# Beginning of a cross-attention and feed-forward kernel: Wq loaded first, K and V products spread over the first block

**Profiler page.** One profiled execution on the slowest core, in us unless ns is written; L12 is line 12 of the kernel. 1 busy time (PEld: TensorE's weight loads), 2 busy tenths in 40 slices (PEclk: granted clock), 3 DMA queues, 4 the chain that ended last, 5 costly groups with the idle time before them and its releaser, 6 DMA issues.

```text
span 1047.2 us, 19009 instructions
## 1 busy us (share of the span) xinstructions
PE 1022.3 (98%) x5796; PEld 818.2 (78%) x5796; DVE 733.0 (70%) x2073; ACT 580.3 (55%) x1616; POOL 653.8 (62%) x584
## 2 busy tenths in 40 slices
PE   8889999999999889999999999999999999999998
PEld 7567777777777668888888888888888888888887
DVE  6668788788787887566696656678656769555554
ACT  3678888889898844443544443355344454434331
POOL 2475666565678669657497667476755659575630
PEclk9979999999999999999999999999999999999999
DMA  9102223222343143211155121127221215222102
GB/s 340 40 25 76 84 85 82 81 90 70 100 122 102 64 143 128 81 61 41 41 159 164 41 92 58 54 70 228 68 71 52 60 41 174 88 61 62 41 21 81
DMA packets 77970, 92.69 MB, mean 89 GB/s; under 512 B 5296, under 2 KB 42672, under 8 KB 77872
## 3 DMA queue, kind: packets, MB, share of 16 engines
q1 hardware_dynamic: 77440, 91.51, 27.4%
q10 hardware_dynamic: 432, 0.01, 0.0%
HBM read 74.72 MB, written 16.78 MB: 87 GB/s over the span
## 4 chain that ended last, share of the span: by engine, by line
PE 87%; DVE 6%; ACT 4%; issue 2%; DMA 1%; SPq 0%; DVEq 0%; ACTq 0%
PE bank L589 26%; PE bank L591 25%; PE bank L590 25%; PE bank L647 4%; ACT sc L876 3%; PE bank L636 3%; PE bank L615 2%; PE bank L656 2%; DVE sc L1229 1%; DMA wq_raw<-in_wqT 1%; PE bank L664 1%; ACT pT L869 1%; DVE xn L1106 1%; DVE xT_lo L1118 1%; DVE xT_hi L1111 0%
## 5 line engine op out<-in xcount | busy, mean ns | idle before, releaser
L1282 DVE TENSOR_TENSOR res<-bank,res 128x512 f32<-128x512 f32 x256 | 175.5, 688 | 156.7 <-PE bank L591 153.7
L1439 POOL TENSOR_TENSOR sc<-sc,row_inv 128x512 f32<-128x512 f32 x128 | 140.0, 1096 | 122.5 <-DVE row_inv L1218 122.3
L961 ACT ACTIVATE part<-bank,b_col 128x512 f32<-128x512 f32 x128 | 88.1, 688 | 205.4 <-PE bank L591 205.2
L876 ACT ACTIVATE sc<-sc,neg_max 128x128 f32<-128x128 f32 x512 | 198.2, 392 | 6.0 <-DVE neg_max L1229 5.9
L589 PE MATMUL bank<-w_hi,h_lo 128*128 128x512 f32 x512 | 199.6, 390 | 0.2
L591 PE MATMUL bank<-w_hi,h_hi 128*128 128x512 f32 x512 | 199.4, 389 | 0.0
L590 PE MATMUL bank<-w_lo,h_hi 128*128 128x512 f32 x512 | 199.2, 389 | 0.0
L589 PE MATMUL bank<-op_hi,a_lo 128*128 128x512 f32 x448 | 176.8, 395 | 0.9 <-ACT part L961 0.9
L591 PE MATMUL bank<-op_hi,a_hi 128*128 128x512 f32 x448 | 174.6, 390 | 0.0
L590 PE MATMUL bank<-op_lo,a_hi 128*128 128x512 f32 x448 | 174.4, 389 | 0.0
L975 ACT ACTIVATE h_hi<-part 128x512 fp32r<-128x512 f32 x128 | 81.0, 633 | 141.5 <-DVE part L1259 138.8
(11 more groups left out here) (81 smaller groups left out, 1862.8 us busy)
## 6 DMA issues: line engine op xcount, KB each, us to landing
a_raw<-in_w SPq DMA_DIRECT2D x64, 256.0 KB, 3.1
w_raw<-in_w SPq DMA_DIRECT2D x32, 512.0 KB, 3.5
xn<-in_x SPq DMA_DIRECT2D x32, 256.0 KB, 2.6
res<-in_x SPq DMA_DIRECT2D x32, 256.0 KB, 2.6
x_between<-res SPq DMA_DIRECT2D x32, 256.0 KB, 2.1
xn<-x_between SPq DMA_DIRECT2D x32, 256.0 KB, 3.5
res<-x_between SPq DMA_DIRECT2D x32, 256.0 KB, 3.9
out<-res SPq DMA_DIRECT2D x32, 256.0 KB, 2.6
```

Source lines behind the costliest of these rows:

```text
L876: last = act.activation(sc[:, n, t, :], sc[:, n, t, :], ACT.Exp, bias=neg_max[:, n, t:t + 1], scale=-1.0, accum_out=row_sum[:, n, t:t + 1])
L961: act.activation(part[k][:], UP_BANK[X][:, :], ACT.Relu if k == 3 else ACT.Identity, bias=b1_col[:, m:m + 1]).then_inc(lifted, 1)
L1282: dve.tensor_tensor(res_of(t), ACC_BANK[t % 4][:, :], res_of(t), ALU.add).then_inc(added, 1)
L1439: pool.tensor_tensor(sc[:, n], sc[:, n], row_inv[:, n, :].unsqueeze(2).to_broadcast([P, 4, KEYS]), ALU.mult).then_inc(scaled, 1)
```

**Timings so far.**

- median of 3 runs: 1045.93 us (1044.58 to 1046.82)
- the profiled execution, own time: 1048.94 us
- its span: 1047.2 us
- TensorE busy: 1022.3 us (98%)
- VectorE busy: 733.0 us (70%)
- ScalarE busy: 580.3 us (55%)
- GpSimd busy: 653.8 us (62%)
- mean granted TensorE clock: 0.993

**Reference program.**

```python
x = x + xattn(layernorm(x), ctx, ctx, mask, Wq, bq, Wk, bk, Wv, bv, Wo, bo)
x = x + ffn(layernorm(x), W1, b1, W2, b2)

# xattn: 16 heads of 32; x is (2, 2048, 512), ctx is (2, 128, 512), all float32
q = heads(x_normed @ Wq.T + bq)
k = heads(ctx @ Wk.T + bk)
v = heads(ctx @ Wv.T + bv)
scores = einsum('bhqd,bhkd->bhqk', q, k) / sqrt(32)
scores = where(mask == 0, -1e9, scores)
out = einsum('bhqk,bhkd->bhqd', softmax(scores), v) @ Wo.T + bo
# ffn: relu(h @ W1 + b1) @ W2 + b2, 512 -> 2048 -> 512
```

**Modification.** Wq is loaded right after the first x tiles, in four pieces with a semaphore each, and ScalarE and VectorE split all of it (GpSimd split the last quarter before). The first q runs its products with the high part of x first, and those with the low part at the end. Of K only product 0 stands ahead of the first q; K products 1 to 3 and both V products are spread over slots 0 to 14 of block 0. Only the first quarter of Wk's columns is loaded early; the rest, and Wv, are loaded after the next x tiles. The PSUM banks of x, K and V, and the place of wk_raw, are changed to fit.

```diff
-KV_SLOTS = {0: "k", 1: "v"}
+KV_STEPS = {0: ("k", 1, 0, 4), 3: ("k", 2, 0, 4), 4: ("v", 0, 0, 2), 5: ("v", 0, 2, 4), 9: ("k", 3, 0, 4),
+            10: ("v", 1, 0, 2), 14: ("v", 1, 2, 4)}
...
-        X_BANK, K_BANK, V_BANK = JOB_BANK + RING_BANK, bank[0:2] + RING_BANK, RING_BANK
+        X_BANK, K_BANK, V_BANK = RING_BANK + S_BANK[1:3], [bank[0], bank[4], bank[7], bank[6]], [bank[7], bank[7]]
...
 (SyncE)
+            for k in range(KC):
+                sp.dma_start(wq_raw[:, k, :], wqT[k * P:(k + 1) * P, :]).then_inc(in_wq[k], 16)
             sp.dma_start(ctx_raw[:], rows(ctxT)).then_inc(in_k, 16)
-            sp.dma_start(wk_raw[:], rows(wkT)).then_inc(in_k, 16)
-            sp.dma_start(wq_raw[:], rows(wqT)).then_inc(in_wq, 16)
+            sp.dma_start(wk_raw[:, :, :P], rows(wkT)[:, :, :P]).then_inc(in_k, 16)
             sp.dma_start(mask_sb[:, 0], mask_v[0, 0]).then_inc(in_mask[0], 16)
-            sp.dma_start(wv_raw[:], rows(wvT)).then_inc(in_v, 16)
-            sp.dma_start(bv_row[:], bv.to_broadcast([P, D])).then_inc(in_bv, 16)
 
             for t in range(TILES):
                 sp.wait_ge(x_done, t + 1)
                 sp.dma_start(xn[:, t, :], x_v[1, 0, t]).then_inc(in_x[t], 16)
+            sp.dma_start(wk_raw[:, :, P:], rows(wkT)[:, :, P:]).then_inc(in_wk, 16)
+            sp.dma_start(wv_raw[:], rows(wvT)).then_inc(in_v, 16)
+            sp.dma_start(bv_row[:], bv.to_broadcast([P, D])).then_inc(in_bv, 16)
...
 (TensorE)
+            def k_product(c):
+
+                pe.wait_ge(in_k if c == 0 else in_wk, 32 if c == 0 else 16)
+                if c == 2:
+                    pe.wait_ge(q_out, 2)
+                elif c == 3:
+                    pe.wait_ge(q_out, 3)
...
+            def v_steps(b, k0, k1):
+
+                if k0 == 0 and b == 0:
+                    pe.wait_ge(in_v, 16)
+                    pe.wait_ge(k_ready, 3)
+                elif k0 == 0:
+                    pe.wait_ge(q_out, 4)
+                for k in range(k0, k1):
...
+            def first_q(dst):
+
+                tok = slice(0, P)
+                pe.wait_ge(x_hi_done, TILES)
+                for k in range(KC):
+                    pe.wait_ge(wq_ready, k + 1)
+                    pe.matmul(dst[:, :], wq_hi[:, k, tok], xT_hi[0][:, k, :], start=(k == 0), stop=False)
+                    pe.matmul(dst[:, :], wq_lo[:, k, tok], xT_hi[0][:, k, :], start=False, stop=False)
+                pe.wait_ge(x_out, TILES)
+                for k in range(KC):
+                    last = pe.matmul(dst[:, :], wq_hi[:, k, tok], xT_lo[0][:, k, :], start=False, stop=(k == KC - 1))
+                last.then_inc(job_done, 1)
...
             for t in range(TILES):
                 x_turn(X_BANK[t], t, t + 1)
-            pe.wait_ge(in_k, 32)
             k_product(0)
-            k_product(1)
-            pe.wait_ge(x_out, TILES)
-            k_product(2)
-            pe.wait_ge(wq_ready, KC - 1)
-            pe.wait_ge(wq_split, 2)
-            job_steps(JOB_BANK[0], "q0", 0, 0, KC)
-            pe.wait_ge(k_ready, 2)
+            first_q(JOB_BANK[0])
+            pe.wait_ge(k_ready, 1)
...
+                    if blk.first and (kind, k0) == ("q0", 0):
+                        pe.wait_ge(k_ready, GROUPS)
+                    if blk.first and (kind, which, k0) == ("q", 3, 0):
+                        pe.wait_ge(v_ready, 1)
+                    if blk.b == 1 and blk.prev().first and (kind, which, k0) == ("q", 1, 0):
+                        pe.wait_ge(v_ready, B)
...
-                        if blk.first and c == 1:
-                            pe.wait_ge(k_ready, GROUPS)
+                        if blk.first and c > 0:
+                            pe.wait_ge(k_ready, c + 1)
                         scores(blk, c)
                     projections(blk, u)
-                    if blk.first and KV_SLOTS.get(u) == "k":
-                        k_product(3)
-                    if blk.first and KV_SLOTS.get(u) == "v":
-                        pe.wait_ge(in_v, 16)
-                        v_product(0)
-                        v_product(1)
+                    if blk.first and u in KV_STEPS:
+                        kind, which, k0, k1 = KV_STEPS[u]
+                        if kind == "k":
+                            k_product(which)
+                        else:
+                            v_steps(which, k0, k1)
...
 (ScalarE)
+            for k in range(KC):
+                act.wait_ge(in_wq[k], 16)
+                act.activation(wq_hi[:, k, :], wq_raw[:, k, :], ACT.Copy).then_inc(wq_hi_done, 1)
             for t in range(TILES):
                 x_hi(t, X_BANK[t], t, 0)
-            act.wait_ge(in_wq, 16)
-            for k in range(KC - 1):
-                act.activation(wq_hi[:, k, :], wq_raw[:, k, :], ACT.Copy).then_inc(wq_hi_done, 1)
...
 (VectorE)
+            wq_lo_out(0)
+            wq_lo_out(1)
             for t in range(TILES):
                 normalise(t, 1)
+            wq_lo_out(2)
+            wq_lo_out(3)
             for t in range(TILES):
                 x_lo(t, X_BANK[t], t, 0)
             k_out(0)
-            for k in range(KC - 1):
-                dve.wait_ge(wq_hi_done, k + 1)
-                dve.tensor_tensor(wq_lo[:, k, :], wq_raw[:, k, :], wq_hi[:, k, :].bitcast(F32),
-                                  ALU.subtract).then_inc(wq_ready, 1)
-            k_out(1)
-            k_out(2)
-            for t in range(TILES):
+            for t in range(TILES // 2):
                 count(t, 32)
                 mean(TILES + t, t)
...
+                if blk.first and u in KV_STEPS and KV_STEPS[u][3] == KC:
+                    kind, which, _, _ = KV_STEPS[u]
+                    if kind == "k":
+                        k_out(which)
+                    else:
+                        v_out(which)
...
 (GpSimd)
             rstds(1)
-            pool.wait_ge(in_wq, 16)
-            split(wq_raw[:, KC - 1, :], wq_hi[:, KC - 1, :], wq_lo[:, KC - 1, :], wq_split, 0)
             make_bias(blocks_first[0])
```

More of the change, by code:

```diff
@@ L329, in build @@
         wo_raw = sb("wo_raw", [P, KC, D], at=stage_at + 4 * KC * D)
-        wk_raw = sb("wk_raw", [P, KC, D], at=pT_at)
+        wk_raw = sb("wk_raw", [P, KC, D], at=stage_at + 8 * KC * D + 4 * D)
         ctx_raw = sb("ctx_raw", [P, KC, B * KEYS], at=oT_at + 4 * GROUPS * BLOCK)
@@ L348, in build @@
         in_mask = [sem(f"in_mask{b}") for b in range(B)]
-        in_k, in_v, in_bv, in_wq, in_wo = sem("in_k"), sem("in_v"), sem("in_bv"), sem("in_wq"), sem("in_wo")
+        in_k, in_wk, in_v, in_bv, in_wo = sem("in_k"), sem("in_wk"), sem("in_v"), sem("in_bv"), sem("in_wo")
+        in_wq = [sem(f"in_wq{k}") for k in range(KC)]
         in_rows, in_cols = sem("in_rows"), sem("in_cols")
@@ L402, in build @@
         biased = sem("biased")
-        wq_split = sem("wq_split")
         wo_step = sem("wo_step")
@@ L486, in attention @@
                 if blk.before_last():
-                    sp.wait_ge(wq_ready, KC - 1)
-                    sp.wait_ge(wq_split, 2)
+                    sp.wait_ge(wq_ready, KC)
                     sp.wait_ge(wo_step, 2 * KC)
@@ L653, in p_v @@
                 pe.wait_ge(pT_ready, of.at(UNITS, TILES * (c + 1)))
+                if of.first and c == 0:
+                    pe.wait_ge(v_ready, 1)
+                if not of.first and of.b == 1 and of.prev().first and c == 0:
+                    pe.wait_ge(v_ready, B)
                 for j in range(4):
@@ L658, in p_v @@
                 last.then_inc(pv_done, 1)
-            def v_product(b):
-                pe.wait_ge(k_ready, GROUPS)
-                for k in range(KC):
+            def k_product(c):
[4 more added lines that the diff above has]
+                    pe.wait_ge(q_out, 3)
+                for k in range(KC):
+                    last = pe.matmul(K_BANK[c][:, 0:B * KEYS], wk_raw[:, k, c * P:(c + 1) * P], ctx_raw[:, k, :],
+                                     start=(k == 0), stop=(k == KC - 1))
+                last.then_inc(k_done, 1)
+            def v_steps(b, k0, k1):
[5 more added lines that the diff above has]
+                for k in range(k0, k1):
                     last = pe.matmul(V_BANK[b][:, :], ctx_raw[:, k, b * KEYS:(b + 1) * KEYS], wv_raw[:, k, :],
                                      start=(k == 0), stop=(k == KC - 1))
-                last.then_inc(v_done, 1)
+                if k1 == KC:
+                    last.then_inc(v_done, 1)
             def product(n, p, q):
@@ L756, in attention @@
                         if blk.first and u == min(X_SLOTS):
-                            pe.wait_ge(v_ready, B)
+                            pe.wait_ge(k_ready, 2)
                         x_turn(ring(blk, "x", t), t, blk.x_no(t) + 1)
@@ L866, in pT_out @@
                     wait(act, pv_done, of.at(GROUPS, c - 1))
-                    if of.first and c == 0:
-                        act.wait_ge(k_done, GROUPS)
```

(12 more changed lines are left out.)

**After the run.** The kernel now needs 0.65% less time.

The changed kernel takes 1040.01 us, the median of four runs (1039.15 to 1040.84); beside them the kernel before took 1045.95 us. The ratio is 0.9935, 95% interval [0.9918, 0.9953]. On a second occasion, in six runs, it took 1039.56 us against 1045.8 us, ratio 0.9934 [0.9916, 0.9953].

What follows compares the result with a forecast made beforehand. The prediction took TensorE, busy 98% of the span, as the bound. Block 1 some 6 us earlier, plus 2 us saved after it, less 0.5 us for bank waits, made 7.5 us: 1038.5 us, range 1033 to 1043.5 us.

Steps and rivals of the forecast that it cites:

- the early Wq brings the first scores forward by 4.3 us: Beginning: Wq lands at about 8.5 us instead of 13.4 us, so first scores start near 17.1 us, 4.3 us earlier.
- nothing is lost without the wait: Before the first q: x turns, one K product and first q follow almost gapless; two K products, about 3.6 us, move into block 0.
- block 0 took 37.6 us and would take 36 us: First scores to block 1: about 37.6 us before, 36 us expected, since ScalarE's own work there is about 35 us.
- block 1 would start 6 us earlier: End of block 0: with earlier first scores and a shorter block 0, block 1 starts some 6 us earlier.
- spread K and V fill the holes: At 40 to 58 us: spread products fill TensorE's idle time, 1.1 us and 1.5 us in the worst 2 us slices.
- the long V stretch: At 27.3 us: V's 6.87 us leaves the single stretch, where ScalarE ran dry after 29.37 us; no separate saving stated.
- 2 us of idle and clock behind block 0 are saved: After block 1's earlier start: of 2 us of idle and 3 us lost to the clock, 2 us counted as saved.
- new waits on shared banks cost 0.5 us: Waits on PSUM banks shared after the change: a charge of 0.5 us against the saving.
- The way to be slower: TensorE's queue: k_ready and v_ready waits bring half clock earlier and 10 us longer, costing 5 us: 1049 us; slower 0.06.

**Why the prediction was right in its time and wrong in part of its reasons.**

The main cause of the measured 5.9 us is the place of the V products. In the kernel before they are one stretch of 6.87 us on TensorE in slot 1 of block 0; the turns of the softmax rows stand behind it, and ScalarE, which sets the pace of this block later, has nothing to do for 8.29 us. With the full change but V alone back in slot 1 the kernel took 1044.2 us against 1045.8 us before, and ScalarE's gap was 10.06 us: 4.6 us of the 6.2 us measured on that occasion are gone with this one edit. From the other side, with Wq loaded late as before, three K products in the wait for it and only V and the last K product spread over later slots, the kernel took 1039.47 us, ratio 0.9927 [0.9908, 0.9945], as fast as with the full change (1040.01 and 1039.56 us, ratios 0.9935 and 0.9934). What the last K product adds to V was not measured by itself.

- That the early Wq brings the first scores forward by 4.3 us, and block 1 with them: the size was right (21.44 to 17.54 us, 3.9 us), the worth was not. With the early Wq kept and K and V put back in slots 0 and 1 the kernel took 1045.63 us, ratio 0.9992 [0.9982, 1.0002]; its first scores came 4.1 us early and its second group only 0.4 us. The wait for Wq had hardly been idle: two K products of together 3.6 us stood in it, and TensorE idled 0.69 us. Loading Wq early takes away the wait and puts these products behind the first scores. The prediction said that they move, but charged nothing for it, since they would fill idle time of TensorE between 40 and 58 us. In the changed kernel they start at 19.46 and 27.42 us, right behind the first scores and ahead of that idle time; in the kernel before TensorE was busy in full in this part, from 22 to 38 us. That is the step that failed.
- That nothing is lost without the wait: the reverse run shows the same trade. With Wq late and the spread kept, but K products 1 and 2 in the slots, TensorE idled 4.03 us ahead of the first q and the kernel took 1045.92 us, ratio 0.9996 [0.9986, 1.0006]. Wq's load and the place of K1 and K2 only pay as a pair; either pairing, both early or both late, gives 1039.5 to 1040 us.
- That block 0 took 37.6 us and would take 36 us: misread. At 21.44 + 37.6 = 59.0 us the fourth group of scores of block 0 was running (58.20 to 60.29 us), and block 1 began at 69.42 us. Block 0 took 48.0 us and takes 44.3 us in the traces. ScalarE was busy for 32 us of it in both kernels, not 35 us; the rest is its gaps. That block 1 would start 6 us earlier came near the 7.6 us of the traces and the 5.9 us of the medians because two errors met, too much credit for the early start and too little for the spread. That part was luck.
- That spread K and V fill the holes: the direction was right, and the spread is worth more than the 1.6 us that it was given. TensorE's idle time in block 0 fell from 7.7 to 4.8 us, though two K products more stand in it. What pays most is the end of the long V stretch ahead of these holes (4.6 us come back with V alone), which the prediction named and gave no price of its own.
- That 2 us of idle and clock behind block 0 are saved: about right in size. At the same mean clock of 0.998 the kernels are 3.9 us apart, so some 2 us of the 6 us go with the clock; this is an estimate from runs grouped by it. In the profiled execution of before, TensorE was busy for 0.54 us and 0.80 us of two slices of 2 us, 50 to 54 us; in the second of them the granted clock fell to 0.50, the lower of its two levels (1.2 GHz), and stayed there to about 62.7 us. The page "TensorE: Matmul & The Clock Gate" of the Trainium skill, under "What's actually happening", says that the throttled level is the default and that activity releases it; the trace agrees, since full speed came back after TensorE had been busy again. The changed kernel still has slices in which TensorE is busy for 1.09 us and 1.16 us of 2 us, without a drop in its profiled execution.
- That new waits on shared banks cost 0.5 us: right in size. The only such wait of TensorE in the changed kernel is 0.6 us, for V's first half to be read before the fourth q.
- The way to be slower, new waits that bring 10 us more of half clock, did not occur: no run of the changed kernel had a mean clock below 0.998. (Its 5 us on top of 1045.93 us would have given 1051 us, not 1049 us.) A small case of it did occur in an experiment: with Wq late, K0 to K2 in its wait and two tiles' statistics moved behind the first scores, TensorE waited 2.48 us for normalised x, the clock fell to 0.50, and the time was 1043.13 us; with the statistics back in their place it was 1039.47 us.

The gain can't be split into a sum over the single shifts in block 0: edits change the clock too, and three of the seven runs show a part that only works with another.

**What to carry to other kernels.**

Before a wait is removed, look at what fills it: if it is useful work that then moves onto the path, the gain is the wait minus that work, here 3.9 minus 3.6 us. Look next for a long stretch of the bounding engine ahead of the first work of the engine that will be the bottleneck soon after, and cut it up over the slots in which the bounding engine would idle. Undo such a change half by half in both pairings: here neither half alone gave a gain clear of noise, and only a third combination, with the wait left and filled, showed which part did the work.

**What was not expected of the hardware.**

VectorE's low parts of Wq cost 3.38 us for three in the kernel before: taken singly 0.69, 1.76 and 1.09 us, where all four in the changed one take 0.68 to 0.70 us, for the same 128x512 instruction. In the kernel before GpSimd ran its own split of Wq and then the mask bias at that time, both over 128x512; in the changed one it worked on 128x4 tiles or not at all. The two timelines, VectorE (all three, then the second alone) and GpSimd of the kernel before:

```profile
14.06 3.38 DVE L1181 TENSOR_TENSOR wq_lo<-wq_raw,wq_hi 128x512 fp32r<-128x512 f32 x3 [0.19 <-ACT wq_hi L890]
```

```profile
14.67 1.76 DVE L1181 TENSOR_TENSOR wq_lo<-wq_raw,wq_hi 128x512 fp32r<-128x512 f32 x1
```

```profile
14.15 1.73 POOL L1415 TENSOR_TENSOR wq_lo<-wq_raw,wq_hi 128x512 fp32r<-128x512 f32 x1
15.96 2.26 POOL L1432 TENSOR_SCALAR mask_bias<-mask_sb 128x512 f32<-128x512 int32 x1
```

The long one, from 14.67 us, ended at 16.43 us, 0.55 us after GpSimd's first (14.15 to 15.88 us). The mask bias took 2.26 us here and 1.94 us in the changed kernel. The page "SBUF — State Buffer" of the Trainium skill, under "Who interferes with whom", says that a VectorE instruction with two SBUF inputs contends with a GpSimd instruction that reads SBUF. The trace agrees in kind; no run here changed GpSimd's share alone.

The mean clock of a run of the same kernel before varied from 0.993 to 0.998, and the median time of its runs with it from about 1049 to 1044.7 us. In the one that was profiled, all of the half-speed time that the rows show lies between 52 and 73 us. Where it lies in the other runs was not seen, so that the whole spread comes from there is not shown.
